# Graph network, two blocks, 8 graphs a core: t and v of the first pair as one product, weighings by graph, fourth pair ahead of the third

### What does this kernel compute?

```python
def gcn(x, adj, W, b): return adj @ (x @ W) + b          # per graph: x 128x256, adj 128x128, W 256x256
def reference(x, adj, nodemask, W1, b1, W2, b2, W3, b3, Wqk, Wv):
    h = relu(layernorm(x))
    h = relu(gcn(h, adj, W1, b1)); h = relu(gcn(h, adj, W2, b2))
    x = x + gcn(h, adj, W3, b3)
    h = relu(layernorm(x))
    q, k = split(h @ Wqk); v = h @ Wv
    w = mask * sum(q * (adj @ (k * mask)), -1) / sqrt(256)
    return x + softmax(w over the 128 nodes)[:, None] * v
```

### What does the change do?

M and wv are now kept side by side in one tile, so that for the two graphs of pair 0 t and v are one product with 512 columns to the right (steps tv:0 and tv:1); their v parts stay in the two PSUM banks until the softmax has been done. The t of pair 2 is a product for each graph (tg:4, tg:5), and every weighing is a step for one graph. The remaining v products are in another order around turn_w and turn_p. x and adj of pair 3 are loaded ahead of those of pair 2, and the statistics of pair 3 are made first. The cast of the first layer's output is by chunk for pair 1 too. The remainder of wv is made by VectorE, and the masked h2 and its remainder for pair 3 by GpSimd. The diff, cut to its core:

```diff
-BY_CHUNK = {"o1": (0,), "o2": ()}
+BY_CHUNK = {"o1": (0, 1), "o2": ()}
+T_BY_GRAPH = (2,)
+T_WITH_V = (0,)
 UNSCALED = (0, 1)
+MASKED_ON_POOL = (3,)
 CENTERED_ON_DVE = (1,)
 WEIGHTS = ("w1", "w2", "w3", "wv")
 SOFTMAX = ((0, 1, 2, 3),)
 graph:4 pair:1 graph:5 pair:0 graph:6 graph:7
 """
 SP_ORDER = """
-x:0 x:1 first:0 adj:1 weight:w1 weight:w2 x:2 adj:2 weight:w3 x:3 adj:3 qk:0 qk:1 b3:0 weight:wv
+x:0 x:1 first:0 adj:1 weight:w1 weight:w2 x:3 adj:3 weight:w3 x:2 adj:2 qk:0 qk:1 b3:0 weight:wv
 """
 PE_ORDER = """
 warm:12 zT:0/0 zT:1/1 o1:0/2 o1:1/3 s2:0/4 s2:1/5 o2:0/6 zT:3/7 o2:1/0 o1:3/1 zT:2/2 s3:0/3 s2:3/4 x1:0/5 o1:2/7
-o2:3/6 s3:1/1 s2:2/3 x1:1/0 s3:3/2 o2:2/4 m:0/5 h2T:0/7 x1:3/6 agg:0/1 m:1 s3:2/3 h2T:1/0 agg:1/4 x1:2/2 h2T:3/6 t:0/7
-t:1/3 t:3/5 h2T:2/1 agg:3/2 agg:2/4 t:2/0 v:4/6 v:3/3 turn_w:0/2 v:0/1 v:1/4 turn_p:0/7 v:2/5 v:5/0 v:6/2 v:7/7
+o2:3/6 s3:1/1 s2:2/3 x1:1/0 s3:3/2 o2:2/4 m:0/5 h2T:0/7 x1:3/6 agg:0/1 m:1 s3:2/3 h2T:1/0 agg:1/4 x1:2/2 h2T:3/6 tv:0/7
+tv:1/5 t:1/3 t:3/0 h2T:2/1 agg:3/2 agg:2/4 tg:4/6 tg:5/3 v:4/1 turn_w:0/2 v:3/4 v:2/0 turn_p:0/2 v:5/6 v:6/3 v:7/2
 """
 ACT_ORDER = """
 center:0 zT_hi:0 zT_hi:1 o1:0 o1:1 s2:0 h:3 s2:1 zT_hi:3 o2:0 h:2 o1:3 zT_hi:2 s3_hi:0 o2:1 qk_hi:0 s2:3 o1:2 o2:3
 agg:1 h2T_hi:3 h2:2 h2m_hi:2 h2T_hi:2 agg:3 agg:2 exp:0 p_col:0 scale_v:0
 """
 DVE_ORDER = """
-stats1:0 aggr1:0 minus_mean:0 stats1:1 aggr1:1 scale_aT:0 center:1 scale_aT:1 w_hi:w1 w_lo:w1 zT_lo:0 w_hi:w2 zT_lo:1 stats1:2 o1_hi:0 o1_lo:0
-stats1:3 o1_hi:1 aggr1:3 aggr1:2 o1_lo:1 shift1:3 aT_hi:0 w_hi:w3 w_hi:wv shift1:2 zT_lo:3 aT_hi:1 o2_hi:0 o1_hi:3
+stats1:0 aggr1:0 minus_mean:0 stats1:1 aggr1:1 scale_aT:0 center:1 scale_aT:1 w_hi:w1 w_lo:w1 zT_lo:0 w_hi:w2 zT_lo:1 stats1:3 aggr1:3 o1_hi:0 o1_lo:0
+o1_hi:1 o1_lo:1 shift1:3 stats1:2 aggr1:2 aT_hi:0 w_hi:w3 shift1:2 zT_lo:3 aT_hi:1 o2_hi:0 w_hi:wv w_lo:wv o1_hi:3
 o1_lo:3 s3_lo:0 zT_lo:2 o2_hi:1 x1:0 stats2:0 aT_hi:3 aggr2:0 o1_hi:2 o2_hi:3 o1_lo:2 s3_lo:1 shift2:0 x1:1 stats2:1
 aggr2:1 aT_hi:2 h2m_lo:0 s3_lo:3 shift2:1 o2_hi:2 x1:3 stats2:3 aggr2:3 h2m_lo:1 h2T_lo:0 shift2:3 s3_lo:2 m_lo:0 x1:2
-stats2:2 aggr2:2 h2T_lo:1 shift2:2 h2T_lo:3 weigh:1 h2m_lo:3 h2m_lo:2 h2T_lo:2 weigh:0 weigh:3 weigh:2 least:0 p_row:0
+stats2:2 aggr2:2 h2T_lo:1 weigh:0 shift2:2 h2T_lo:3 weigh:2 weigh:3 weigh:1 h2m_lo:2 h2T_lo:2 weigh:6 weigh:7 weigh:4 weigh:5 least:0 p_row:0
 out:3 out:4 out:2 out:5 out:6 out:7
 """
 POOL_ORDER = """
-pow1:0 pow1:1 w_lo:w2 pow1:3 pow1:2 w_lo:w3 aT_lo:0 add_b3:1 o2_lo:0 aT_lo:1 add_b3:0 qk_lo:0 minus_mask:0 o2_lo:1
-pow2:0 o2_lo:3 aT_lo:3 add_b3:3 pow2:1 qk_lo:1 o2_lo:2 pow2:3 aT_lo:2 add_b3:2 w_lo:wv pow2:2 add_v:0
+pow1:0 pow1:1 w_lo:w2 pow1:3 pow1:2 w_lo:w3 aT_lo:0 o2_lo:0 add_b3:0 aT_lo:1 add_b3:1 qk_lo:0 minus_mask:0 o2_lo:1
+pow2:0 o2_lo:3 aT_lo:3 add_b3:3 pow2:1 qk_lo:1 o2_lo:2 pow2:3 aT_lo:2 add_b3:2 h2m:3 pow2:2 h2m_lo:3 add_v:0
...
+        m_wv_hi = sb("m_wv_hi", [P, C, 2, F], F32R)
+        m_wv_lo = sb("m_wv_lo", [P, C, 2, F], F32R)
+        hi = {k: sb(f"{k}_hi", [P, C, F], F32R)[:] for k in WEIGHTS[:-1]} | {"m": m_wv_hi[:, :, 0], "wv": m_wv_hi[:, :, 1]}
+        lo = {k: sb(f"{k}_lo", [P, C, F], F32R)[:] for k in WEIGHTS[:-1]} | {"m": m_wv_lo[:, :, 0], "wv": m_wv_lo[:, :, 1]}
...
+        def ps_t(p, g):
+            n = GB * p + g
+            if p in T_WITH_V:
+                return psum[:, bank["tv", n], 0:F]
+            return psum[:, bank["tg", n], 0:F] if p in T_BY_GRAPH else by_graph("t", p)[:, g]
+
         def ps_v(n):
-            return psum[:, bank["v", n], 0:F]
+            return psum[:, bank["tv", n], F:2 * F] if n // GB in T_WITH_V else psum[:, bank["v", n], 0:F]
...
+            def h2m_whole(p):
+                pool.wait_ge(h2_made, GB * on_act["h2", p])
+                pool.tensor_tensor(s2[p][:], h[p][:], mask_col[:, GB * p:GB * (p + 1)].unsqueeze(2).broadcast_to([P, GB, F]), ALU.mult).then_inc(h2m_made, 1)
+
+            def h2m_low(p):
+                pool.wait_ge(h2m_hi_made, on_act["h2m_hi", p])
+                pool.wait_ge(h2m_made, on_pool["h2m", p])
+                pool.tensor_tensor(node_lo[p][:], s2[p][:], node_hi[p][:].bitcast(F32), ALU.subtract).then_inc(h2m_lo_pooled, 1)
...
-            def weigh(p):
-
-                if on_dve["weigh", p] == 1:
+            def weigh(n):
+
+                p, g = divmod(n, GB)
+                if on_dve["weigh", n] == 1:
                     dve.wait_ge(minus_mask_made, 1)
                 dve.wait_ge(agg_made, on_act["agg", p])
-                dve.wait_ge(t_done, on_pe["t", p])
+                if p in T_WITH_V:
+                    dve.wait_ge(tv_done, on_pe["tv", n])
+                elif p in T_BY_GRAPH:
+                    dve.wait_ge(tg_done, on_pe["tg", n])
+                else:
+                    dve.wait_ge(t_done, on_pe["t", p])
                 q, first = place[p]
-                for g in range(GB):
-                    n = p * GB + g
-                    last = nc.vector.scalar_tensor_tensor(out=agg[p][:, g], in0=by_graph("t", p)[:, g], scalar=minus_mask[:, n:n + 1],
-                                                          in1=agg[p][:, g], op0=ALU.mult, op1=ALU.mult, accum_out=w_col[q][:, first + g:first + g + 1])
-                last.then_inc(w_col_made, 1)
+                nc.vector.scalar_tensor_tensor(out=agg[p][:, g], in0=ps_t(p, g), scalar=minus_mask[:, n:n + 1], in1=agg[p][:, g], op0=ALU.mult,
+                                               op1=ALU.mult, accum_out=w_col[q][:, first + g:first + g + 1]).then_inc(w_col_made, 1)
...
+                if p in MASKED_ON_POOL:
+                    pe.wait_ge(h2m_lo_pooled, on_pool["h2m_lo", p])
+                else:
+                    pe.wait_ge(h2m_lo_made, on_dve["h2m_lo", p])
...
+            def product_t_graph(n):
+
+                p, g = divmod(n, GB)
+                pe.wait_ge(h2T_hi_made, on_act["h2T_hi", p])
+                take_bank("tg", n)
+                terms = [(ps_t(p, g), feat_hi[p][:, c, g], feat_lo[p][:, c, g], hi["m"][:, c], lo["m"][:, c]) for c in range(C)]
+                passes(terms, ("high", "right"), first=True)
+                pe.wait_ge(h2T_lo_made, on_dve["h2T_lo", p])
+                passes(terms, ("left",), final=True).then_inc(tg_done, 1)
+
+            def product_t_and_v(n):
+
+                p, g = divmod(n, GB)
+                if on_pe["tv", n] == 1:
+                    pe.wait_ge(weight_lo_made["m"], 1)
+                    pe.wait_ge(weight_lo_made["wv"], 1)
+                pe.wait_ge(h2T_hi_made, on_act["h2T_hi", p])
+                take_bank("tv", n)
+                terms = [(psum[:, bank["tv", n], :], feat_hi[p][:, c, g], feat_lo[p][:, c, g], m_wv_hi[:, c].rearrange("p k f -> p (k f)"),
+                          m_wv_lo[:, c].rearrange("p k f -> p (k f)")) for c in range(C)]
+                passes(terms, ("high", "right"), first=True)
+                pe.wait_ge(h2T_lo_made, on_dve["h2T_lo", p])
+                passes(terms, ("left",), final=True).then_inc(tv_done, 1)
...
-                pe.wait_ge(w_col_made, max(on_dve["weigh", p] for p in SOFTMAX[q]))
+                pe.wait_ge(w_col_made, max(on_dve["weigh", GB * p + g] for p in SOFTMAX[q] for g in range(GB)))
```

More of the change, by code:

```diff
@@ L130, in gnn_kernel @@
         qk_lo = sb("qk_lo", [P, C, 2, F], F32R)
-        hi = {k: sb(f"{k}_hi", [P, C, F], F32R) for k in WEIGHTS + ("m",)}
-        lo = {k: sb(f"{k}_lo", [P, C, F], F32R) for k in WEIGHTS + ("m",)}
+        m_wv_hi = sb("m_wv_hi", [P, C, 2, F], F32R)
+        m_wv_lo = sb("m_wv_lo", [P, C, 2, F], F32R)
+        hi = {k: sb(f"{k}_hi", [P, C, F], F32R)[:] for k in WEIGHTS[:-1]} | {"m": m_wv_hi[:, :, 0], "wv": m_wv_hi[:, :, 1]}
+        lo = {k: sb(f"{k}_lo", [P, C, F], F32R)[:] for k in WEIGHTS[:-1]} | {"m": m_wv_lo[:, :, 0], "wv": m_wv_lo[:, :, 1]}
         x_pair = per_pair("x_pair", [P, GB, F])
@@ L215, in gnn_kernel @@
         h2m_hi_made, h2m_lo_made = sem("h2m_hi_made"), sem("h2m_lo_made")
+        h2m_made, h2m_lo_pooled = sem("h2m_made"), sem("h2m_lo_pooled")
         h2T_done, h2T_hi_made, h2T_lo_made = sem("h2T_done"), sem("h2T_hi_made"), sem("h2T_lo_made")
         agg_done, agg_made = sem("agg_done"), sem("agg_made")
-        t_done, v_done = sem("t_done"), sem("v_done")
+        t_done, tg_done, tv_done, v_done = sem("t_done"), sem("tg_done"), sem("tv_done"), sem("v_done")
         w_col_made, w_turned, w_least_made = sem("w_col_made"), sem("w_turned"), sem("w_least_made")
@@ L288, in weight_low @@
                 pool.wait_ge(weight_hi_made[name], 1)
-                pool.tensor_tensor(lo[name][:], raw[name][:], hi[name][:].bitcast(F32), ALU.subtract).then_inc(weight_lo_made[name], 1)
+                pool.tensor_tensor(lo[name], raw[name][:], hi[name].bitcast(F32), ALU.subtract).then_inc(weight_lo_made[name], 1)
             def qk_low(d):
@@ L324, in _ @@
             step = {"minus_mask": negate_mask, "w_lo": weight_low, "qk_lo": qk_low, "pow1": lambda p: power(1, p), "pow2": lambda p: power(2, p),
```

(26 more changed lines are left out.)

### What does the profiler show before the change?

How to read it: one execution, slowest core, us unless ns; L and a number is a source line. 1 busy time by engine, 2 the same in 40 slices (tenths; PEclk the granted TensorE clock), 3 DMA queues, 4 the chain that set the end, 5 groups by cost and what they waited for, 6 DMA issues and landing times.

```text
span 57.2 us, 1146 instructions; the slowest of 8 cores (56.1 to 57.2 us)
## 1 busy us (share of the span) xinstructions
PE 51.6 (90%) x395; PEld 47.4 (83%) x395; DVE 42.9 (75%) x132; ACT 32.6 (57%) x67; POOL 29.8 (52%) x34
## 2 busy tenths in 40 slices
PE   1999693999899999999999999999999999999900
PEld 0343583899899999999999999999999999989800
DVE  2048916999782859998785999999979999538630
ACT  4405143055467993964957997979978781036000
POOL 4004500270699969988999787699840000002600
PEclk9999999999999999999999999999999999999997
DMA  0694899996300000000000000000000000000694
GB/s 0 155 297 138 216 258 302 331 287 188 126 0 0 11 6 0 0 0 0 0 0 0 0 0 17 0 0 0 0 0 0 0 0 0 0 11 0 232 359 143
DMA packets 3029, 4.40 MB, mean 77 GB/s; under 512 B 336, under 2 KB 1488, under 8 KB 3024
## 3 DMA queue, kind: packets, MB, share of 16 engines
q1 hardware_dynamic: 3024, 4.33, 25.2%
HBM read 3.28 MB, written 1.05 MB: 76 GB/s over the span
## 4 chain that ended last, share of the span: by engine, by line
PE 70%; DMA 11%; DVE 10%; SPq 3%; issue 1%; DVEq 0%
PE psum L599 57%; DMA w_raw<-in_w 11%; PE psum L688 6%; PE psum L639 3%; PE psum L722 3%; DVE feat_lo L486 2%; DVE stats L443 2%; SPq L231 1%; DVE w_hi L427 1%; DVE feat_lo L499 1%; DVE w_lo L431 1%; DVE x_pair L562 1%; DVE feat_hi L492 1%; SPq L237 1%; SPq L234 1%
## 5 line engine op out<-in xcount | busy, mean ns | idle before, releaser
L298 POOL TENSOR_TENSOR rstd<-mv,minus_half 128x2 f32<-128x2 f32 x8 | 7.1, 894 | 7.9 <-DVE mv L452 7.9
L443 DVE BATCH_NORM_STATS2 stats<-x_pair 128x6 f32<-128x256 f32 x16 | 6.0, 417 | 2.5 <-DMA x_pair<-in_x 2.4
L335 ACT ACTIVATE h<-x_pair,shift,rstd 128x256 f32<-128x256 f32 x12 | 6.6, 596 | 1.9 <-DVE shift L459 1.9
L322 POOL TENSOR_TENSOR x_pair<-x_pair,agg 128x512 f32<-128x512 f32 x1 | 1.3, 1293 | 9.8 <-ACT agg L407 9.8
L317 POOL TENSOR_TENSOR feat_lo<-feat,feat_hi 128x512 fp32r<-128x512 f32 x4 | 5.4, 1355 | 1.0 <-DVE feat_hi L508 0.9
L361 ACT ACTIVATE feat<-psum,first 128x256 f32<-128x256 f32 x8 | 3.4, 470 | 4.4 <-PE psum L599 4.3
L611 PE MATMUL psum<-zeros 128*128 128x512 bf16 x12 | 4.7, 577 | 1.2 <-DVE zeros L419 1.2
L308 POOL TENSOR_TENSOR x_pair<-x_pair,b_all 128x512 f32<-128x512 f32 x4 | 5.6, 1411 | 0.0
L599 PE MATMUL psum<-w_hi,feat_hi 128*128 128x256 f32 x32 | 5.4, 291 | 0.2 <-DVE feat_hi L495 0.2
L599 PE MATMUL psum<-w_hi,feat_lo 128*128 128x256 f32 x32 | 5.3, 289 | 0.0
L599 PE MATMUL psum<-w_lo,feat_hi 128*128 128x256 f32 x32 | 5.1, 282 | 0.0
(11 more groups left out here) (97 smaller groups left out, 149.9 us busy)
## 6 DMA issues: line engine op xcount, KB each, us to landing
x_pair<-in_x SPq DMA_DIRECT2D x4, 256.0 KB, 5.1
w_raw<-in_w SPq DMA_DIRECT2D x3, 256.0 KB, 6.6
qk<-in_qkT SPq DMA_DIRECT2D x2, 256.0 KB, 7.5
out<-x_pair SPq DMA_DIRECT2D x4, 128.0 KB, 1.9
out<-x_pair SPq DMA_DIRECT2D x2, 256.0 KB, 2.2
aT<-in_adjT SPq DMA_DIRECT2D x3, 128.0 KB, 6.6
wv_raw<-in_wv SPq DMA_DIRECT2D x1, 256.0 KB, 7.4
first<-in_first SPq DMA_DIRECT2D x1, 134.0 KB, 4.3
```

What stands on the lines that cost most here:

```text
L298: pool.tensor_tensor(rstd[p][:], mv[p][:, :, 1], minus_half[:], ALU.pow).then_inc(rstd_made[layer], 1)
L335: nc.scalar.activation(dst[p][:, g], x_pair[p][:, g], ACT.Relu, bias=shift[p][:, g:g + 1], scale=rstd[p][:, g:g + 1]).then_inc(made, 1)
L443: last = nc.vector.bn_stats(stats[p][:, g, 0:6], x_pair[p][:, g, :])
```

### What were the times without the change?

| | |
|---|---|
| median of 3 runs | 58.62 us (58.43 to 58.79) |
| profiled execution: its own time | 59.04 us |
| profiled execution: span, slowest core | 57.2 us (cores: 56.1 to 57.2) |
| mean granted TensorE clock of the cores | 0.993 to 1.000 |
| TensorE matmul busy | 51.6 us (90%), 395 instructions |
| VectorE busy | 42.9 us (75%) |
| ScalarE busy | 32.6 us (57%) |
| GpSimd busy | 29.8 us (52%) |
| chain that ended last | PE 70%, DMA 11%, DVE 10%, SPq 3% |

### What was expected?

TensorE was taken to bound the kernel from 14.6 to 54.4 us. Plus 0.7 us at the end, less 0.2 for the early order and some for small gaps, netted about +0.1: 58.7 us, range 58.0 to 59.3.

### Did it help?

New time over old: 1.0298, so slower.

The change made the kernel slower: 60.47 us median (60.18 to 60.80) against 58.62 us, ratio 1.0298, 95% interval 1.0246 to 1.035. That is 1.85 us more, outside the forecast range.

What follows compares the result with a forecast made beforehand.

Steps and rivals of the forecast that it cites:

- the wide product: Pair 0's t and v: 12 products of 512 columns replace 24 of 256, removing 12 fixed costs, 0.15 us saved.
- turn_w 0.7 us later: End of TensorE's order: two v products now precede turn_w and one goes behind, so it starts 0.7 us later.
- a chain of 4.47 us: Softmax, scale_v and add_v behind turn_w: fixed length, 4.47 us from turn_w to the store of pair 0.
- falls into idle time: Moving wv_lo to VectorE and the fourth pair's masked remainder to GpSimd was claimed to fill idle time; no cost given.
- The early gain: Second pair's cast by chunk, without statistics ahead: TensorE goes on about 0.2 us sooner; may give back 0.05.
- small gaps in the middle: Middle of the kernel: small gaps were to give back some time; no size of their own given.
- +0.7 for the end: Last stores: graph 6 goes at 55.1 and graph 7 at 55.6 us instead of 54.9, though TensorE ends earlier.
- 0.3 us called uncertain: Stores at the end: how far their issues overlap was left uncertain by 0.3 us.
- the second step that failed: Netting: plus 0.7, less 0.2 and some of the small gaps, issue overlap uncertain by 0.3, to about +0.1 us.

### Why was the prediction wrong?

The forecast was 58.7 us within 58.0 to 59.3, likeliest no change; measured were 60.47 us, a ratio of 1.0298. Two causes make up the loss seen in the traces: a softmax that starts later (0.75 us), and an early part in which TensorE waits for VectorE and GpSimd (0.55 us in the median over the cores, 0.62 on the core that ended last).

**The main cause, 0.75 us: the softmax starts later.** With the wide product the v of graphs 0 and 1 is computed ahead of turn_w, the transposition that opens the softmax. What follows it (softmax, scaling, adding, stores in order) took 4.95 us to the issue of the last store but one, and took 4.97 before, although less work of TensorE stood behind it. So work moved ahead of turn_w moves the end. The stretch from the transposition of pair 0's h2 to turn_w grew from 15.44 to 16.20 us in the median. With t, v and their order at the end put back, it returned to 15.44 us and the ratio fell from 1.0298 to 1.0092. The prediction had this mechanism and its size: turn_w 0.7 us later, and a chain of 4.47 us behind it (4.46 measured). Behind that store's issue the median over the cores grew by another 0.21 us (2.88 to 3.09) and returned to 2.86 with the end put back; the last store then took 1.9 us to land instead of 2.2. On the core that ended last this stretch was 2.74 us before and after. Why the landing differs was not isolated.

**The second cause, 0.55 us: wv on VectorE, and GpSimd's order.** The prediction said that moving the remainder of wv to VectorE "falls into idle time". This step failed. Rounding wv and making its remainder took 0.42 and 1.65 us right ahead of the cast of the first layer's output of pair 3. That cast started 0.20 us later than before and then took 1.50 us instead of 0.92, beside an addition of GpSimd; TensorE stood idle for 0.69 us on every core. VectorE had been idle for only 0.73 us ahead of that cast in the profile of before, against 1.1 us for the two steps at the durations that their like has elsewhere (0.42 and 0.69). In the changed kernel with wv moved away the gap there was 1.24 us (core 0): undisturbed the two steps would just have fitted, but beside GpSimd they took 2.07. Moved to VectorE in the kernel before, with nothing else changed, this part cost 1.47 us up to h2T of the first pair (25.10 to 26.57) and gave a ratio of 1.0258. In the full change the other orders make good a part of it.

The other part of this cause is in no term of the prediction: the change also puts an addition of b3 on GpSimd behind the second layer's remainder of pair 0 instead of ahead of it. It brings an addition beside the cast, and it makes GpSimd's remainder for pair 1 some 0.4 us later (18.4 us after the cast of w1, against 18.0). While TensorE lost 0.69 us at the cast, this did not show. With the two wv steps moved to an earlier place on VectorE that wait was gone, and TensorE waited 0.37 to 0.40 us for GpSimd's remainder instead; up to h2T the stage took 25.50 us in the median, hardly less than 25.65, and the ratio stayed at 1.0258. With that and the end both put back, the ratio was 1.0136 and the same wait was there. That GpSimd's order makes this wait is read from the traces; no run put that order back alone.

**How VectorE and GpSimd hold each other up.** Beside GpSimd's addition of b3 the cast took 1.50 us; with that addition made to wait it took 0.41 us, though it started at the same point (12.7 us after the cast of w1). This agrees with the Trainium skill, SBUF — State Buffer, section "Who interferes with whom": a cast can take the port pair that VectorE shares with GpSimd, an operation with two inputs in SBUF needs its reading side, and the second to come waits for the whole of the first. In the timeline of the kernel after, the cast, 0.41 us by itself, ends 0.28 us after the addition that started ahead of it, and the remainder of wv, 0.69 us by itself, ends 0.55 us after GpSimd's step beside it: roughly what waiting for the whole of the first gives, 0.13 to 0.14 us short of it. But the wait was only moved: with the addition held back, TensorE waited 1.15 us for GpSimd's next remainder, and the ratio was 1.0253.

**The early gain was counted as lasting.** The prediction took off 0.2 us for the cast of pair 1 by chunk and for the statistics moved. The dependent product did start 0.12 us sooner. Alone in the kernel before, though, this order gave a ratio of 1.0024 (0.9988 to 1.0061): TensorE then came to a remainder of GpSimd 0.29 us too soon. The prediction had also hoped that small gaps in the middle would close; the stretch from x1 to h2T of pair 0 did shrink by 0.14 us, which was too little.

**The wide product was sized well.** Forecast were 0.15 us saved; 12 products of 512 columns took 2.75 us where 24 of 256 take 2.88, so 0.13 us.

**The sum.** The forecast had +0.7 for the end, in which the 0.15 us of the wide product are already taken off. Less 0.2 for the early order that leaves +0.5. It came down to +0.1 by small gaps that no row gives a size for and by 0.3 us called uncertain, which belong into the range and not into the centre. That is the second step that failed. On the core that ended last the measured terms are +0.75 up to turn_w, -0.03 behind it and +0.62 for the early part, early gain included.

**What stays open.** On that core 0.44 us more are the later landing of the first weight. It differs by over 1 us from core to core in both kernels and was not traced to the change; with it the terms give the 1.78 us by which the span grew, close to the 1.85 us between the medians. Moving wv's steps to another stretch of VectorE is no clean repair, since that stretch depends on the landing of wv: VectorE waited up to 2.06 us for it there. The masked remainder on GpSimd was not tried alone; with the end undone and that remainder still on GpSimd, the stretch from h2T of pair 0 to turn_w was 15.44 us, the same as before.

### What carries over to other kernels?

Where a fixed chain ends the kernel, count what stands ahead of its first step, not only what TensorE saves in all: here 0.13 us saved was paid for with 0.75 us of later start. Before a step is moved to another engine, take the idle time at that very place, subtract the step at its duration beside the neighbour that runs at the same time, and look at who waits behind it. Where TensorE waits for two engines by turns, removing the longer wait shows the other: here 0.69 us for VectorE gave way to 0.4 us for GpSimd. A gain at an early wait is worth only what the next engine in line can follow; here it was GpSimd, and it could not.

### What did the runs show of the hardware?

- A cast of 128x512 fp32 in SBUF took 0.41 to 0.43 us alone and 1.50 us beside a GpSimd addition over the same shape that had started ahead of it (by 0.51 us in the kernel after, by 0.12 us with the early order alone); where the cast had started 0.08 us ahead of the addition, it took 0.43 us; a subtraction of two SBUF operands took 0.69 us alone and 1.65 beside GpSimd. A subtraction that reads PSUM kept its 0.68 to 0.69 us beside GpSimd.
- fp32r products at a granted clock of 1.0 follow each other at 0.120 us for 256 columns and 0.229 us for 512, each with its own weight load of 128 columns: 0.011 us saved for each pair of products joined.
- The same load of 256 KB (wv), issued at about the same time, let VectorE's cast of it start anywhere from 15.7 to 17.6 us on the cores of one run (wv moved and the end put back).
